# Moving the float16 casts of q and k from VectorE to ScalarE, with new instruction orders on all engines

**Trace summary.** The page is one execution under the profiler, slowest core; times in us unless marked ns, Lnnn a source line. Parts: engine busy times, 40 slices in busy tenths (PEclk is TensorE's granted clock), DMA queues, the critical chain, the costliest instruction groups (busy, mean ns, idle before and its releaser), DMA issues.

```text
span 1993.9 us, 49805 instructions
## 1 busy us (share of the span) xinstructions
PE 1811.9 (91%) x18528; PEld 1263.6 (63%) x18528; DVE 1456.2 (73%) x3401; ACT 1063.4 (53%) x2426; POOL 861.9 (43%) x1087
## 2 busy tenths in 40 slices
PE   5999999984689999999999999999999999989996
PEld 4898888873456565656566565656665666656542
DVE  5656666573558887888788888878888888878754
ACT  2444444442366565656565565656565656656561
POOL 6000000102225555555556555555555555555455
PEclk8999999997789999999999999999999999999998
DMA  3111111102555565645465555656554555656421
GB/s 114 33 30 28 29 35 37 37 21 70 86 95 111 108 114 109 120 95 122 89 125 102 125 103 114 110 110 118 100 121 97 131 103 114 114 107 111 98 74 58
DMA packets 129763, 180.13 MB, mean 90 GB/s; under 512 B 35858, under 2 KB 67730, under 8 KB 129362
## 3 DMA queue, kind: packets, MB, share of 16 engines
q1 hardware_dynamic: 129556, 177.38, 43.5%
HBM read 114.58 MB, written 52.32 MB: 84 GB/s over the span
## 4 chain that ended last, share of the span: by engine, by line
PE 59%; DVE 6%; issue 5%; DMA 4%; SPq 2%; ACT 1%; POOL 0%; DVEq 0%; POOLq 0%; ACTq 0%
PE p_gen L1020 11%; PE p_gen L1051 10%; PE p_scores_t L1103 6%; PE p_scores L1085 6%; PE p_gen L1061 5%; PE p_attn_even L1132 4%; PE p_gen L1040 4%; PE p_attn_even L1125 4%; DMA q_stack<-zero_rows 3%; PE p_attn_odd L1125 3%; PE p_gen L1011 2%; DVE row_max L1338 2%; PE p_scores L1082 2%; PE p_scores_t L1108 2%; DVE qk_pieces L1302 2%
## 5 line engine op out<-in xcount | busy, mean ns | idle before, releaser
L1163 ACT ACTIVATE probs_t<-p_scores_t,f_exp 128x282 f32<-128x282 f32 x1152 | 537.4, 495 | 421.6 <-PE p_scores_t L1103 369.2
L1338 DVE TENSOR_REDUCE row_max<-p_scores 128x3 f32<-128x423 f32 (+1 forms) x896 | 489.2, 567 | 184.1 <-PE p_scores L1085 166.8
L1103 PE MATMUL p_scores_t<-q_stack,k_stack 96*128 96x282 f16 x1024 | 269.9, 290 | 8.8 <-ACT probs_t L1163 6.2
L1200 POOL TENSOR_TENSOR ln_rstd<-ln_var_eps,minus_half 128x1 f32<-128x1 f32 (+1 forms) x160 | 88.5, 553 | 410.9 <-DVE ln_var_eps L1268 410.8
L1085 PE MATMUL p_scores<-k_stack,q_stack 96*128 96x141 f16 x2048 | 224.3, 229 | 44.7 <-DVE row_max L1338 25.7
L1020 PE MATMUL p_gen<-normed_t,wq_t 128*128 128x282 f16 x1920 | 261.5, 286 | 0.8 <-DVE normed_t L1290 0.8
L1051 PE MATMUL p_gen<-wo_t,attn_out_t 128*128 128x512 f16 (+1 forms) x960 | 232.4, 379 | 0.0
L1085 PEld LDWEIGHTS p_scores<-k_stack,q_stack 96*128 96x128 f16 x2048 | 158.8, 99 | 104.0 <-DVE row_max L1338 37.9
L1020 PEld LDWEIGHTS p_gen<-normed_t,wq_t 128*128 128x128 f16 x1920 | 183.5, 98 | 42.6 <-DVE normed_t L1290 1.1
L1224 POOL TENSOR_TENSOR qk_pieces<-qk_f,qk_pieces 128x282 f16<-128x282 f32 x160 | 118.8, 742 | 183.6 <-DVE qk_pieces L1302 183.6
L1061 PE MATMUL p_gen<-wf_t,normed_t 128*128 128x512 f16 (+1 forms) x640 | 165.8, 406 | 4.6 <-DVE normed_t L1290 4.6
(11 more groups left out here) (158 smaller groups left out, 3577.2 us busy)
## 6 DMA issues: line engine op xcount, KB each, us to landing
q_stack<-stack_scratch SPq DMA_DIRECT2D x128, 282.0 KB
stack_scratch<-qk_pieces SPq DMA_DIRECT2D x32, 705.0 KB, 3.6
row_sums_spread<-row_sums_inverse SPq DMA_DIRECT2D x64, 282.0 KB
out_h<-h_after_attention SPq DMA_DIRECT2D x64, 256.0 KB
k_stack<-stack_scratch SPq DMA_DIRECT2D x128, 70.5 KB
attn_even<-attn_odd SPq DMA_DIRECT2D x256, 35.2 KB, 2.0
kernel_tokens<-k_out SPq DMA_DIRECT2D x32, 256.0 KB, 3.3
h_rows<-kernel_tokens SPq DMA_DIRECT2D x64, 128.0 KB
```

The costliest lines, as they stand in the source:

```text
L1103: ins = pe.matmul(pst[k % 2][:, 0:2 * S], T.ks[p.par][0:MROWS, g, S * b:S * b + P], T.qs[p.par][0:MROWS, g, c0:c0 + 2 * S], start=True, st ...
L1163: act.activation(pt[b][:, g, 2 * S * h:2 * S * h + 2 * S], pst[k % 2][:, 0:2 * S], ACT.Exp, scale=T.f_exp[:, 0:1]).then_inc(e_exp, 1)
L1338: dve.tensor_reduce(mx[:].rearrange("p r g -> p (r g)")[:, j0:j0 + n], psc[k % 2][:, 0:S * n].rearrange("p (j t) -> p j t", j=n), AX.X, AL ...
```

**Old kernel.**

| From the profile | |
|---|---|
| profiled execution: time, span | 1995.82 us, 1993.9 us |
| busy, whole span: TensorE, VectorE, ScalarE, GpSimd | 1811.9, 1456.2, 1063.4, 861.9 us |
| busy from 600 to 1900 us: TensorE, VectorE, ScalarE, GpSimd | 1236.22, 1058.23, 782.72, 710.22 us |
| granted TensorE clock from 600 to 1900 us | 0.98 of full |
| VectorE casts of q and k, 545 to 1900 us | 150, 79.0 us |

**Task.**

```python
h = _L0_tok_ref(A, B, x, log_dt, 512)                # 64 x 64 x 512
h = jnp.concatenate([h, txt], axis=1)                # 64 x 141 x 512
h = h + attn(_layernorm(h), w_qkv, b_qkv, w_out, b_out)
h = h + ffn(_layernorm(h), weight, bias)

# attn
fused = x @ w_qkv.T + b_qkv                          # q 512, k 128, v 128
sim  = jnp.einsum('bgrsd,bgtd->bgrst', q, k) / math.sqrt(16)
out  = jnp.einsum('bgrst,bgtd->bgrsd', softmax(sim), v)
return out @ w_out.T + b_out
# ffn: weight rounded to -1, 0, 1 times its mean absolute value
```

**Modification.** ScalarE makes the high piece from the float32 copy that it wrote itself, VectorE's step is taken out, and the lists of all five engines are made anew, so that VectorE's instructions with two SBUF ports and GpSimd's are meant not to meet. The waits and the destinations of the cast stay as they were. Of the lists, the stretches around the first pair's casts are shown.

```diff
 ORDER = {
...
     "ACT": parse("""
...
-        E.10.0@0 E.11.0@0 E.12.0@0 XREM.0.0@2 E.13.0@0 E.14.0@0 QK.0.0@2 E.15.0@0 QK.1.0@2 E.16.0@0 LN2P.0.0@-5 QK.2.0@2
-        E.17.0@0 OUT0.0.0@-1 OUT1.0.0@-1 QK.3.0@2 E.0.1@0 E.1.1@0 YA0.0.0@0 YB0.0.0@0 LN2P.0.0@-4 QK.4.0@2 E.2.1@0 E.3.1@0
...
+        QK.0.0@2 QKP.0.0@2 LN2P.0.0@-5 QK.1.0@2 E.14.0@0 E.15.0@0 QKP.1.0@2 E.16.0@0 QK.2.0@2 QKP.2.0@2 OUT0.0.0@-1 E.17.0@0
+        YB0.0.0@0 QK.3.0@2 E.0.1@0 YA0.0.0@0 QKP.3.0@2 E.1.1@0 E.2.1@0 LN2P.0.0@-4 QK.4.0@2 OUT1.0.0@-1 E.3.1@0 E.4.1@0
...
     "DVE": parse("""
...
-        T1.0.0@6 LN2Y.0.0@-5 T1.0.0@7 MT.0.1@0 S.0.0@1 S.1.0@1 LN2S.0.0@-4 S.2.0@1 S.3.0@1 QKP.0.0@2 S.4.0@1 QKP.1.0@2
-        LN2.0.0@-4 S.5.0@1 S.6.0@1 RECIP.0.1@-1 QKP.2.0@2 S.7.0@1 LN2Y.0.0@-4 S.8.0@1 QKP.3.0@2 LN1S.0.0@8 S.9.0@1 S.10.0@1
-        QKP.4.0@2 S.11.0@1 S.12.0@1 S.13.0@1 T2.0.0@-5 MP.0.0@1 T2.0.0@-4 S.0.1@1 S.1.1@1 S.2.1@1 LN1.0.0@8 F.0.0@-5 F.0.0@-4
...
+        MT.0.1@0 LN2Y.0.0@-5 S.0.0@1 S.1.0@1 LN2.0.0@-4 S.2.0@1 S.3.0@1 S.4.0@1 S.5.0@1 RECIP.0.1@-1 S.6.0@1 S.7.0@1 S.8.0@1
+        S.9.0@1 S.10.0@1 LN2Y.0.0@-4 LN1S.0.0@8 S.11.0@1 S.12.0@1 S.13.0@1 T2.0.0@-5 MP.0.0@1 S.0.1@1 T2.0.0@-4 S.1.1@1
...
             @block.scalar
...
+                        elif kind == "QKP":
+                            act.wait_ge(taken["QK"], p.at(R + 1, k + 1))
+                            if k == 0 and not (p.early()):
+
+                                act.wait_ge(spilled[p.par], p.half(16))
+                            y = yq[k % 2 if p.par == 0 else (k + 1) % 2][:]
+                            if k < R:
+                                dst = qn[p.par][:, 0, 0:QC].rearrange("p (b r t) -> p b r t", b=2, r=R)[:, :, k, :]
+                                y = y.rearrange("p (b t) -> p b t", b=2)
+                            else:
+                                dst = qn[p.par][:, 0, QC:]
+                            act.copy(dst, y).then_inc(q_hi, 1)
...
             @block.vector
...
-                        elif kind == "QKP":
-                            dve.wait_ge(taken["QK"], p.at(R + 1, k + 1))
...
-                            dve.tensor_copy(dst, y).then_inc(q_hi, 1)
```

More of the change, by code:

```diff
@@ L679 @@
     "SP": parse("""
[L680 to L683, removed]
@@ L684 @@
-        STORE.0.0@-3 MMOVE.0.0@2 STORE.0.0@-2
+        QKLOAD.0.0@1 SSTORE.0.0@-1 SUMS.0.1@-1 STORE.0.0@-6 BCAST.0.0@-1 SLOAD.0.1@-1 MMOVE.0.1@0 LOAD.0.0@8 SSTORE.0.1@-1
+        RELOAD.0.0@-3 BCAST.0.1@-1 LOAD.0.0@9 RELOAD.0.0@-2 SUMS.0.0@0 RELOAD.0.0@-1 SPILL.0.0@2 SLOAD.0.0@0 MMOVE.0.0@1
+        STORE.0.0@-5 QKLOAD.0.0@2 SSTORE.0.0@0 STORE.0.0@-4 SUMS.0.1@0 BCAST.0.0@0 MMOVE.0.1@1 LOAD.0.0@10 SLOAD.0.1@0
+        LOAD.0.0@11 RELOAD.0.0@0 SSTORE.0.1@0 LOAD.0.0@12 BCAST.0.1@0 RELOAD.0.0@1 SPILL.0.0@3 SUMS.0.0@1 STORE.0.0@-3
@@ L685 @@
+        MMOVE.0.0@2 STORE.0.0@-2 SLOAD.0.0@1
     """),
     "PE": parse("""
[L687 to L699, removed]
@@ L700 @@
-        S.12.0@2 T2.0.0@-3 E.5.1@1 E.6.1@1 PV1.0.0@1 S.13.0@2 S.0.1@2 E.7.1@1 F.0.0@-3 E.8.1@1 E.9.1@1 T2.0.0@-2 S.1.1@2
-        E.10.1@1 T2.0.0@-1 S.2.1@2 E.11.1@1 MT.0.0@2 E.12.1@1 F.0.0@-2 S.3.1@2 E.13.1@1 V.0.0@3 E.14.1@1 E.15.1@1
+        V.0.0@1 E.14.1@-1 S.4.1@0 E.15.1@-1 PV0a.0.1@-1 PV0b.0.1@-1 T1.0.0@5 E.16.1@-1 S.5.1@0 E.17.1@-1 F.0.0@-6 PV0.0.1@-1
+        E.0.0@0 E.1.0@0 S.6.1@0 V.1.0@1 S.7.1@0 S.8.1@0 E.2.0@0 Oa.0.0@-5 E.3.0@0 S.9.1@0 E.4.0@0 S.10.1@0 PV1a.0.1@-1 S.11.1@0
+        PV1b.0.1@-1 S.12.1@0 PV1.0.1@-1 E.5.0@0 E.6.0@0 O.0.0@-5 E.7.0@0 E.8.0@0 Oa.0.0@-4 O.0.0@-4 T1.0.0@6 E.9.0@0 S.13.1@0
@@ new lines @@
+        E.10.0@0 T1.0.0@7 E.11.0@0 PV0a.0.0@0 PV0b.0.0@0 E.12.0@0 MT.0.1@0 E.13.0@0 QK.0.0@2 E.14.0@0 S.0.0@1 S.1.0@1 QK.1.0@2
+        S.2.0@1 S.3.0@1 E.15.0@0 QK.2.0@2 S.4.0@1 E.16.0@0 S.5.0@1 PV0.0.0@0 E.17.0@0 S.6.0@1 S.7.0@1 QK.3.0@2 S.8.0@1 S.9.0@1
+        E.0.1@0 E.1.1@0 S.10.0@1 QK.4.0@2 E.2.1@0 S.11.0@1 S.12.0@1 PV1a.0.0@0 E.3.1@0 T2.0.0@-5 E.4.1@0 S.13.0@1 PV1b.0.0@0
+        PV1.0.0@0 S.0.1@1 T2.0.0@-4 E.5.1@0 E.6.1@0 S.1.1@1 F.0.0@-5 S.2.1@1 E.7.1@0 E.8.1@0 F.0.0@-4 E.9.1@0 S.3.1@1 S.4.1@1
@@ new lines @@
+        E.10.1@0 MT.0.0@1 E.11.1@0 S.5.1@1 E.12.1@0 PV0a.0.1@0 PV0b.0.1@0 E.13.1@0 E.14.1@0 PV0.0.1@0 E.15.1@0 V.0.0@2 E.16.1@0
+        E.17.1@0 S.6.1@1 Oa.0.0@-3 S.7.1@1 E.0.0@1 E.1.0@1 S.8.1@1 V.1.0@2 S.9.1@1 O.0.0@-3 E.2.0@1 E.3.0@1 S.10.1@1 PV1a.0.1@0
+        PV1b.0.1@0 S.11.1@1 E.4.0@1 E.5.0@1 PV1.0.1@0 E.6.0@1 T1.0.0@8 S.12.1@1 S.13.1@1 E.7.0@1 E.8.0@1 Oa.0.0@-2 E.9.0@1
+        O.0.0@-2 E.10.0@1 E.11.0@1 T1.0.0@9 E.12.0@1 MT.0.1@1 Oa.0.0@-1 E.13.0@1 O.0.0@-1 E.14.0@1 E.15.0@1 S.0.0@2 S.1.0@2
@@ L702 @@
+        QK.0.0@3 S.2.0@2 S.3.0@2 E.16.0@1 E.17.0@1 QK.1.0@3 S.4.0@2 S.5.0@2 QK.2.0@3 S.6.0@2 QK.3.0@3 E.0.1@1 PV0a.0.0@1
+        PV0b.0.0@1 E.1.1@1 E.2.1@1 S.7.0@2 S.8.0@2 PV0.0.0@1 E.3.1@1 QK.4.0@3 S.9.0@2 E.4.1@1 S.10.0@2 T2.0.0@-3 E.5.1@1
+        S.11.0@2 PV1a.0.0@1 PV1b.0.0@1 S.12.0@2 S.13.0@2 E.6.1@1 PV1.0.0@1 E.7.1@1 S.0.1@2 E.8.1@1 F.0.0@-3 E.9.1@1 E.10.1@1
+        T2.0.0@-2 S.1.1@2 T2.0.0@-1 S.2.1@2 E.11.1@1 E.12.1@1 MT.0.0@2 F.0.0@-2 E.13.1@1 S.3.1@2
     """),
     "ACT": parse("""
-        LN1P.0.0@5 E.14.1@-1 E.15.1@-1 XREM.0.1@1 E.16.1@-1 E.17.1@-1 OUT0.0.1@-2 E.0.0@0 E.1.0@0 OUT1.0.1@-2 LN1P.0.0@6
@@ L705 @@
-        E.2.0@0 YA0.0.1@-1 E.3.0@0 YB0.0.1@-1 E.4.0@0 E.5.0@0 E.6.0@0 YA1.0.1@-1 E.7.0@0 YB1.0.1@-1 E.8.0@0 LN1P.0.0@7 E.9.0@0
-        E.10.0@0 E.11.0@0 E.12.0@0 XREM.0.0@2 E.13.0@0 E.14.0@0 QK.0.0@2 E.15.0@0 QK.1.0@2 E.16.0@0 LN2P.0.0@-5 QK.2.0@2
-        E.17.0@0 OUT0.0.0@-1 OUT1.0.0@-1 QK.3.0@2 E.0.1@0 E.1.1@0 YA0.0.0@0 YB0.0.0@0 LN2P.0.0@-4 QK.4.0@2 E.2.1@0 E.3.1@0
-        YA1.0.0@0 YB1.0.0@0 E.4.1@0 E.5.1@0 E.6.1@0 E.7.1@0 OUT0.0.1@-1 E.8.1@0 E.9.1@0 E.10.1@0 E.11.1@0 E.12.1@0 E.13.1@0
-        E.14.1@0 E.15.1@0 E.16.1@0 E.17.1@0 XREM.0.1@2 YB0.0.1@0 YA0.0.1@0 E.0.0@1 E.1.0@1 LN1P.0.0@8 OUT1.0.1@-1 E.2.0@1
@@ L710 @@
[L710 to L713, removed]
+        E.17.1@-1 E.0.0@0 OUT0.0.1@-2 LN1P.0.0@6 E.1.0@0 YA0.0.1@-1 E.2.0@0 OUT1.0.1@-2 YB0.0.1@-1 E.3.0@0 E.4.0@0 E.5.0@0
@@ new lines @@
+        E.6.0@0 LN1P.0.0@7 E.7.0@0 YA1.0.1@-1 YB1.0.1@-1 E.8.0@0 E.9.0@0 E.10.0@0 E.11.0@0 E.12.0@0 E.13.0@0 XREM.0.0@2
+        QK.0.0@2 QKP.0.0@2 LN2P.0.0@-5 QK.1.0@2 E.14.0@0 E.15.0@0 QKP.1.0@2 E.16.0@0 QK.2.0@2 QKP.2.0@2 OUT0.0.0@-1 E.17.0@0
+        YB0.0.0@0 QK.3.0@2 E.0.1@0 YA0.0.0@0 QKP.3.0@2 E.1.1@0 E.2.1@0 LN2P.0.0@-4 QK.4.0@2 OUT1.0.0@-1 E.3.1@0 E.4.1@0
+        YA1.0.0@0 YB1.0.0@0 QKP.4.0@2 E.5.1@0 E.6.1@0 E.7.1@0 E.8.1@0 E.9.1@0 E.10.1@0 E.11.1@0 E.12.1@0 OUT0.0.1@-1 E.13.1@0
+        E.14.1@0 E.15.1@0 LN1P.0.0@8 YB0.0.1@0 E.16.1@0 E.17.1@0 XREM.0.1@2 YA0.0.1@0 OUT1.0.1@-1 E.0.0@1 E.1.0@1 E.2.0@1
@@ new lines @@
+        E.3.0@1 LN1P.0.0@9 E.4.0@1 E.5.0@1 E.6.0@1 YB1.0.1@0 E.7.0@1 E.8.0@1 YA1.0.1@0 E.9.0@1 E.10.0@1 E.11.0@1 E.12.0@1
+        LN2P.0.0@-3 E.13.0@1 E.14.0@1 E.15.0@1 XREM.0.0@3 QK.0.0@3 E.16.0@1 QKP.0.0@3 E.17.0@1 QK.1.0@3 QKP.1.0@3 QK.2.0@3
+        QKP.2.0@3 OUT0.0.0@0 QK.3.0@3 E.0.1@1 LN2P.0.0@-2 E.1.1@1 E.2.1@1 YA0.0.0@1 E.3.1@1 QKP.3.0@3 YB0.0.0@1 QK.4.0@3
+        E.4.1@1 QKP.4.0@3 LN2P.0.0@-1 E.5.1@1 E.6.1@1 OUT1.0.0@0 E.7.1@1 E.8.1@1 YB1.0.0@1 E.9.1@1 E.10.1@1 YA1.0.0@1 E.11.1@1
+        E.12.1@1 E.13.1@1 LN1P.0.0@10 E.14.1@1 E.15.1@1 XREM.0.1@3 E.16.1@1
@@ L714 @@
     """),
     "POOL": parse("""
[L716 to L719, removed]
@@ L720 @@
-        QKP.2.0@3 LN2P.0.0@-2 QKP.3.0@3 BO.0.0@0 QKP.4.0@3 LN2P.0.0@-1 LN1.0.0@10 OUT1.0.0@0 BF.0.0@-2 KREM.0.0@2 OYM0.0.1@0
-        LN1.0.0@11 LN1P.0.0@10 OYM1.0.1@0 BF.0.0@-1 OUT0.0.1@0
+        LN1.0.0@6 LN1P.0.0@5 OUT0.0.1@-2 LN1P.0.0@6 OYM1.0.1@-2 LN1.0.0@7 OUT1.0.1@-2 BO.0.0@-4 LN1P.0.0@7 LN2.0.0@-5 QKP.0.0@2
+        BF.0.0@-5 LN2.0.0@-4 QKP.1.0@2 OYM0.0.0@-1 OYM1.0.0@-1 OUT0.0.0@-1 QKP.2.0@2 LN2P.0.0@-5 QKP.3.0@2 LN2P.0.0@-4
+        OUT1.0.0@-1 QKP.4.0@2 BF.0.0@-4 BO.0.0@-3 LN1.0.0@8 OYM0.0.1@-1 KREM.0.0@1 OYM1.0.1@-1 OUT0.0.1@-1 LN1.0.0@9 LN1P.0.0@8
@@ L722 @@
+        OUT1.0.1@-1 BO.0.0@-2 BO.0.0@-1 LN1P.0.0@9 LN2.0.0@-3 BF.0.0@-3 LN2P.0.0@-3 QKP.0.0@3 LN2.0.0@-2 OYM0.0.0@0 QKP.1.0@3
+        LN2.0.0@-1 OYM1.0.0@0 OUT0.0.0@0 QKP.2.0@3 LN2P.0.0@-2 QKP.3.0@3 BO.0.0@0 QKP.4.0@3 LN2P.0.0@-1 OUT1.0.0@0 BF.0.0@-2
+        BF.0.0@-1 LN1.0.0@10 OYM0.0.1@0 KREM.0.0@2
     """),
     "DVE": parse("""
-        S.3.1@0 V.0.0@1 LN1S.0.0@7 S.4.1@0 LN1Y.0.0@6 S.5.1@0 LN1.0.0@7 T1.0.0@5 S.6.1@0 S.7.1@0 F.0.0@-6 S.8.1@0 S.9.1@0
-        S.10.1@0 RECIP.0.0@-1 S.11.1@0 LN1Y.0.0@7 S.12.1@0 V.1.0@1 O.0.0@-5 LN2S.0.0@-5 S.13.1@0 LN2.0.0@-5 MP.0.1@0 O.0.0@-4
@@ L726 @@
-        T1.0.0@6 LN2Y.0.0@-5 T1.0.0@7 MT.0.1@0 S.0.0@1 S.1.0@1 LN2S.0.0@-4 S.2.0@1 S.3.0@1 QKP.0.0@2 S.4.0@1 QKP.1.0@2
-        LN2.0.0@-4 S.5.0@1 S.6.0@1 RECIP.0.1@-1 QKP.2.0@2 S.7.0@1 LN2Y.0.0@-4 S.8.0@1 QKP.3.0@2 LN1S.0.0@8 S.9.0@1 S.10.0@1
-        QKP.4.0@2 S.11.0@1 S.12.0@1 S.13.0@1 T2.0.0@-5 MP.0.0@1 T2.0.0@-4 S.0.1@1 S.1.1@1 S.2.1@1 LN1.0.0@8 F.0.0@-5 F.0.0@-4
```

(12 more changed lines are left out.)

**Predicted.** TensorE was taken as the bound in the attention part. Its two waits for VectorE gave a ceiling of some 63 us; half, 32 us, off 1999.4 us made 1967 us, between 1938 and 2000 us.

**Effect.** Change in run time: -4.1%.

The changed kernel takes 1917.51 us (median of 4 runs, 1916.88 to 1919.61) against 2001.47 us before in the same series. The ratio is 0.9594 with a 95% interval of 0.9563 to 0.9626: 4.1% faster, some 84 us, where 1967 us (1938 to 2000) was predicted.

What follows compares the result with a forecast made beforehand.

Steps and rivals of the forecast that it cites:

- TensorE is the bound: Attention part, 600 to 1900 us: TensorE busy 1236.2 of 1300 us; most of 62.7 us waiting ends with VectorE, standing behind GpSimd.
- The 150 casts taken off VectorE: Casts of q and k: 79.0 us leaves VectorE, 34 us of it standing still; worth 25 us.
- Shares of the loss by time stood: VectorE behind GpSimd: casts are 34 of the 88 us stood still, 40%; the maxima's second piece would give back 54 us.
- The ceiling: TensorE's waits for feed-forward evictions and row maxima: at most 58.5 us in 1300 us, some 63 us over the part's 1400 us.
- Half of the ceiling: Gain taken as 32 us: new order saves some of the rest but makes new waits, as transfers and port meetings drift.
- The danger: ScalarE's list: exponentials behind query evictions, 0.2 us per cast, 30 us more against 25 us saved, about 2015 us; slower 0.12.

**Why the direction was right and the size was wrong.**

The change gained 84 us (2001.5 to 1917.5 us) because its new instruction orders took two long stands of VectorE behind GpSimd out of nearly every round of four batches. In a round of 91.11 us, one 40-element instruction (the second piece of the row maxima, 0.20 us by itself) stood for 3.34 us and one cast of q or k (0.30 us) for 2.37 us, and TensorE, the busiest engine, idled 4.47 us; after the change it idles 0.22 us in a round of 85.02 us. With nothing but the maxima's instruction replaced by one that never stood (194 to 196 ns; it leaves the second piece out of the computation), the old kernel took 1941.1 us, 60 us less. There the long cast was left, and TensorE's waits for row maxima behind it, 17.4 us from 600 to 1800 us, are most of the 23.6 us still missing.

The prediction forecast 32 us of gain (1967 us, 1938 to 2000 us). It reasoned as follows.

- *TensorE is the bound, and it waits because VectorE stands behind GpSimd.* Right. The clearest case is a run with old orders, casts on ScalarE and the replaced maxima instruction. It took 1992.2 us, with a layer-norm instruction standing for 4.57 us in each round; with that instruction moved by two places in its list, and the power on GpSimd that feeds it by one, it took 1921.2 us.
- *The 150 casts taken off VectorE are worth about 25 us.* Wrong. The casts moved alone gave 1991.6 us against 2000.8 us, and the new orders with the casts still on VectorE gave 1920.8 us, 3.3 us from the full change. The work on VectorE was no limit. Where the casts went without new orders, another VectorE instruction reached GpSimd's unbroken stretch and stood there, so that TensorE's wait of 2.9 us per round kept its length and changed its name. As 25 of the 32 us were put on the casts, that the direction came out right is owed to the other part, the orders, and was to that extent luck.
- *Shares of the loss by time stood: 34 of 88 us are the casts'.* This was the step behind the 25 us, and it is no measure. A stand of 4.57 us cost TensorE a wait of 2.86 us and one of 3.35 us a wait of 2.87 us; the cast's 2.37 us cost 1.3 us; and stands of 0.81 to 1.14 us remain in a kernel whose TensorE idles 0.16 us in a round. A layer-norm instruction that took 1.02 us at a worse place went with waits of 0.3 us. So the price does not follow the time stood. That it depends on what work TensorE still has meanwhile is a reading of the traces and was not tested.
- *The ceiling is TensorE's recorded waits, 63 us.* Too low: it left out what follows a wait. Behind eight of twelve waits of 2.9 us TensorE worked for some 3 to 6 us at the lower clock level; those rounds took 91.07 to 92.92 us, and the four in which the clock stayed at 1.00 took 89.44 to 90.18 us. Over thirteen rounds 19.0 of the 74.7 us saved are such busy time.
- *Half of the ceiling, 32 us, because a fixed order would make new waits.* This was the largest error of size: nearly all of the waits went, not half, and few new ones came. The new orders kept the longest second piece at 0.47 us from 600 to 1800 us, and in those 1200 us TensorE has 2.3 us of waits on record.
- *The danger: exponentials queue behind casts on ScalarE.* It did not come. These 2.3 us are TensorE's waits for exponentials, 0.2 us at most, while ScalarE took on 64.6 us of casts; with the casts on VectorE under the new orders the same wait came to 2.6 us. The price named for it does not add up either: 30 us more against 25 us saved makes about 2004 us, not 2015 us.

The Trainium skill, "SBUF — State Buffer", section "Who interferes with whom", says that casts and tensor-scalar instructions in their two-port modes, and those with two SBUF inputs, can contend on VectorE with GpSimd for one pair of ports, and that the one that issues first keeps the pair for its whole instruction while the other stops. The traces agree as to which instructions stand (a cast for 2.37 us, a layer-norm tensor-scalar for 4.57 us, a two-input instruction for 3.35 us). By the page's words one would expect a stand of one GpSimd instruction, some 1.3 us for the long ones here; the measured stands ran through five and seven of them.

Two things stay open. One is what lets VectorE in between two GpSimd instructions. In one run it got in behind a single one, which GpSimd had begun after a wait of 0.16 us for ScalarE, though the next followed without a gap; in the three long stands it got in only once GpSimd fell idle. The other is why four of twelve equal waits left TensorE's clock at 1.00. That the gain lies in the rounds is shown: of the 78.9 us between the two profiled executions 74.7 us lie in thirteen rounds, 3.8 us ahead of them and 0.4 us behind.

**What to carry to other kernels.**

When a small VectorE instruction is now and then ten times as long as its shortest case, lay GpSimd's timeline beside it: it may be standing, and moving it, or what feeds it, by one or two places can be worth more than moving work to another engine. Price a wait of the busiest engine from several whole repeats of the loop (length, busy time and granted clock of each round), not from the table of waits: what the clock loses behind a wait is counted as busy time, and rounds with the same waits were 4.4 to 7.9 us longer here than one without. And after taking one stand away look for the next: the same wait can come back under another line's name.
